# Even and odd heads on different row halves of the array, with the first scores one head ahead

**Profiler page.** One profiled execution on the slowest core, in us unless ns is written; L12 is line 12 of the kernel. 1 busy time (PEld: TensorE's weight loads), 2 busy tenths in 40 slices (PEclk: granted clock), 3 DMA queues, 4 the chain that ended last, 5 costly groups with the idle time before them and its releaser, 6 DMA issues.

```text
span 943.5 us, 25039 instructions
## 1 busy us (share of the span) xinstructions
PE 859.4 (91%) x7652; PEld 508.5 (54%) x7652; DVE 722.6 (77%) x1865; ACT 637.8 (68%) x1384; POOL 263.8 (28%) x412
## 2 busy tenths in 40 slices
PE   3688699999999999999999999999999997878995
PEld 2243355555555555555555565655555554534885
DVE  7675678888888888878787878787978795753666
ACT  2167267787878777777777777777786775646652
POOL 5102413232423233323232322323222122100233
PEclk9999799999999999999999999999999999989998
DMA  5522543435344343534434342534344224120011
GB/s 151 102 64 75 107 71 70 79 61 89 62 82 71 73 79 68 82 69 73 79 69 83 64 88 51 85 66 73 67 85 68 53 53 87 34 35 3 12 40 40
DMA packets 56534, 65.18 MB, mean 69 GB/s; under 512 B 5723, under 2 KB 50396, under 8 KB 51868
## 3 DMA queue, kind: packets, MB, share of 16 engines
q1 hardware_dynamic: 54754, 63.74, 36.1%
q10 hardware_dynamic: 1728, 0.79, 0.4%
HBM read 42.69 MB, written 20.97 MB: 67 GB/s over the span
## 4 chain that ended last, share of the span: by engine, by line
PE 66%; DMA 14%; issue 5%; DVE 5%; ACT 4%; POOL 2%; SPq 1%; DVEq 1%; ACTq 0%; POOLq 0%
PE e_ps L697 18%; PE o_ps L715 17%; PE s_ps L687 15%; DMA qs<-shiftrow 10%; PE miscY L638 4%; DMA ks<-part_scratch 3%; PE miscX L613 3%; ACT probs L814 2%; PE miscX L678 2%; PE miscY L644 2%; PE miscY L625 2%; DVE rowmax L1035 2%; PE miscX L669 1%; DMA part_scratch<-parts 1%; PE o_ps L771 1%
## 5 line engine op out<-in xcount | busy, mean ns | idle before, releaser
L1035 DVE TENSOR_REDUCE rowmax<-s_ps 128x2 f32<-128x512 f32 x768 | 516.4, 686 | 153.7 <-PE s_ps L687 148.3
L814 ACT ACTIVATE probs<-e_ps 128x512 f32<-128x512 f32 x768 | 444.0, 597 | 188.1 <-PE e_ps L697 182.2
L687 PE MATMUL s_ps<-ks,qs 126*128 126x256 bf16 x1536 | 302.8, 279 | 22.4 <-DMA ks<-part_scratch 16.0
L697 PE MATMUL e_ps<-qs,ks 128*128 128x256 bf16 x1536 | 300.3, 278 | 23.2 <-DMA qs<-shiftrow 14.7
L715 PE MATMUL o_ps<-probs,vext 128*32 128x256 f32 x3072 | 247.7, 395 | 0.1
L697 PEld LDWEIGHTS e_ps<-qs,ks 128*128 128x128 bf16 x1536 | 119.4, 99 | 166.2 <-ACT probs L814 94.2
L687 PEld LDWEIGHTS s_ps<-ks,qs 126*128 126x128 bf16 x1536 | 149.9, 100 | 55.9 <-DVE rowmax L1035 18.7
L715 PEld LDWEIGHTS o_ps<-probs,vext 128*32 128x32 f32 x3072 | 60.7, 108 | 82.8 <-issue 77.6
L355 POOL TENSOR_TENSOR rest<-qk,parts 128x512 f32<-128x512 f32 x46 | 54.1, 1176 | 137.3 <-ACT parts L854 137.3
L363 POOL TENSOR_TENSOR parts<-rest,parts 128x512 bf16<-128x512 f32 x46 | 53.2, 1156 | 3.7
L499 POOL TENSOR_SCALAR var_epsa<-mva 128x2 f32<-128x2 f32 x16 | 3.5, 220 | 162.7 <-DVE mva L1086 162.7
(11 more groups left out here) (127 smaller groups left out, 859.0 us busy)
## 6 DMA issues: line engine op xcount, KB each, us to landing
part_scratch<-parts SPq DMA_DIRECT2D x48, 384.0 KB, 2.7
qs<-part_scratch SPq DMA_DIRECT2D x48, 192.0 KB
ks<-part_scratch SPq DMA_DIRECT2D x48, 192.0 KB
qs<-part_scratch SPq DMA_DIRECT2D x48, 128.0 KB
ks<-part_scratch SPq DMA_DIRECT2D x48, 128.0 KB
qs<-part_scratch SPq DMA_DIRECT2D x48, 64.0 KB
ks<-part_scratch SPq DMA_DIRECT2D x48, 64.0 KB
out<-result SPq DMA_DIRECT2D x16, 128.0 KB, 1.8
```

The costliest lines, as they stand in the source:

```text
L687: last = pe.matmul(s_ps[h % 2][:, q * T:(q + 1) * T], qs[r][0:SHIFT, h, q * 128:(q + 1) * 128], ks[r][0:SHIFT, h, :], start=True, stop=True)
L697: last = pe.matmul(e_ps[h % 2][:, q * T:(q + 1) * T], ks[r][:, h, q * 128:(q + 1) * 128], qs[r][:, h, :], start=True, stop=True)
L814: act.activation(probs[:, h, :], e_ps[h % 2][:, :], ACT.Exp).then_inc(e_done, 1)
L1035: dve.tensor_reduce(rowmax[:, h // HALF, :, h % HALF:h % HALF + 1], s_ps[h % 2][:, :].rearrange("p (q n) -> p q n", q=QT), AX_X, ALU.max). ...
```

**Old kernel.**

- time, median of 3 runs: 940.39 us (940.23 to 941.66)
- profiled execution, own time: 945.52 us
- its span: 943.5 us
- granted TensorE clock, mean: 0.979
- TensorE matmuls, busy: 859.4 us (91%), 7652 instructions
- TensorE weight loads: 508.5 us (54%)
- VectorE: 722.6 us (77%), 1865 instructions
- ScalarE: 637.8 us (68%), 1384 instructions
- GpSimd: 263.8 us (28%)

**Reference program.**

```python
# attention block "A", 16 heads of 8 features
q, k, v = (n(x) @ W.T for W in (Wq, Wk, Wv))
attn = softmax(einsum('bqhd,bkhd->bhqk', q, k) / sqrt(128))
x = x + layernorm(einsum('bhqk,bkhd->bqhd', attn, v))
# encoder block on n(x), float32; M = 2 attention modules, "B0" and "B1", 16 heads of 8
n1 = ln1(x)
mha_probs = softmax(mean(n1, axis=1) @ mha_rw + mha_rb)
scores = einsum('mbhtk,mbhsk->mbhts', q, kk) / sqrt(8)
ctx = einsum('mbhts,mbhsk->mbthk', softmax(scores), v)
x1 = x + sum over m of mha_probs[m] * (ctx[m] @ wo[m] + bo[m])
# then ln2, the best 2 of 8 experts of each sequence (gelu between two products), and the outer layernorm
```

**Patch.**

- The stacks `qs` and `ks` hold even heads on partitions 0 to 47 and odd heads on 64 to 111; the two shift rows stand behind them (48, 49 and 112, 113). Both score matmuls contract over 48 or 50 rows of one half in place of 126 or 128. The zero rows, and with them six clears on VectorE at the start, go.
- The stacking takes 12 DMAs for an instance in place of 6, of half the size each, and a half's shift rows take two DMAs in place of one. The order of heads in the projected columns is changed to fit.
- Scores run one head ahead, and they are issued in turn with the shifted scores, matmul by matmul: `shifted_scores(h, 0)`, `scores(h + 1, 0)`, `shifted_scores(h, 1)`, `scores(h + 1, 1)`. At head 15 the scores of head 0 of the next slot's instance are issued.
- In the loop's slots the smaller TensorE work stands only at odd heads, behind their value products; the tables of ScalarE and VectorE are moved by a head or so to fit (their first lines are shown).

```diff
-SHIFT = 126
+STACK = 48
+ROWS = 64
+STACK_ORDER = [HEAD_ORDER[2 * (p % HALF) + p // HALF] for p in range(H)]
...
          ("maxima B0", None, ("B0", 0), None))
+AHEAD = {"maxima A0": ("A", 1), "attend A0": ("A", 2), "maxima B0": ("B1", 0), "B0": ("A", 3), "B1": ("B0", 1), "A": ("B1", 1),
+         "first B0": ("B0", 1), "first B1": ("B1", 1), "second B0": ("B0", 2), "second B1": ("B1", 2)}
...
-    "B0": [(2, "shift1", "B0", 0, "Y"), (2, "mix", "B", -1, "X"), (4, "route", "A", 1, "Y"), (6, "turn1", "A", 2, "X"),
-           (8, "values", "A", 3, "Y"), (11, "shift0", "B1", 0, "Y"), (14, "turn0", "B0", 0, "X")],
-    "B1": [(2, "shift1", "B1", 0, "Y"), (4, "project", "B1", 1, "Y"), (6, "turn1", "B0", 0, "X"),
-           (7, "values", "B0", 1, "Y"), (9, "norm2", "B", -1, "X"), (10, "shift0", "A", 3, "Y"),
-           (11, "context", "B0", 0, "X"), (15, "turn0", "B1", 0, "X")],
-    "A": [(2, "shift1", "A", 3, "Y"), (2, "norm_x", "A", 4, "X"), (6, "project", "A", 4, "Y"),
-          (6, "turn1", "B1", 0, "X"), (7, "values", "B1", 1, "Y"), (10, "shift0", "B0", 1, "Y"),
-          (11, "norm1", "A", 2, "Y"), (12, "context", "B1", 0, "X"), (14, "project", "B0", 2, "Y"),
-          (14, "turn0", "A", 3, "X")],
+    "B0": [(1, "shift1", "B0", 0, "Y"), (3, "mix", "B", -1, "X"), (5, "values", "A", 3, "Y"), (7, "route", "A", 1, "Y"),
+           (7, "turn1", "A", 2, "X"), (9, "shift0", "B1", 0, "Y"), (13, "turn0", "B0", 0, "X")],
+    "B1": [(1, "shift1", "B1", 0, "Y"), (3, "project", "B1", 1, "Y"), (5, "turn1", "B0", 0, "X"), (7, "values", "B0", 1, "Y"),
+           (9, "shift0", "A", 3, "Y"), (9, "norm2", "B", -1, "X"), (11, "context", "B0", 0, "X"), (15, "turn0", "B1", 0, "X")],
+    "A": [(1, "shift1", "A", 3, "Y"), (1, "norm_x", "A", 4, "X"), (5, "project", "A", 4, "Y"), (7, "turn1", "B1", 0, "X"),
+          (7, "values", "B1", 1, "Y"), (9, "shift0", "B0", 1, "Y"), (11, "norm1", "A", 2, "Y"), (11, "context", "B1", 0, "X"),
+          (13, "project", "B0", 2, "Y"), (15, "turn0", "A", 3, "X")],
...
-        qs = [sb(f"qs{i}", [128, H, T], BF16) for i in range(3)]
-        ks = [sb(f"ks{i}", [128, H, T], BF16) for i in range(3)]
+        qs = [sb(f"qs{i}", [128, HALF, T], BF16) for i in range(3)]
+        ks = [sb(f"ks{i}", [128, HALF, T], BF16) for i in range(3)]
...
-        rowmax = sb("rowmax", [128, 2, QT, HALF])
-        shift = sb("shift", [128, 2, QT, 2 * HALF], BF16)
+        rowmax = sb("rowmax", [128, 2, QT, 2, HALF // 2])
+        shift = sb("shift", [128, 2, QT, 2, 2, HALF // 2], BF16)
...
-        scratch = nc.dram_tensor("part_scratch", (3, 6, KD, H, T), BF16, kind="Internal").ap()
+        scratch = nc.dram_tensor("part_scratch", (3, 6, KD, 2, HALF, T), BF16, kind="Internal").ap()
...
-                sp.dma_start(ks[i][SHIFT:SHIFT + 2, :, :], onerow[:, :].rearrange("p (h n) -> p h n", h=H)).then_inc(ones_in, 16)
+                for base in (0, ROWS):
+                    sp.dma_start(ks[i][base + STACK:base + STACK + 2, :, :],
+                                 onerow[:, :].rearrange("p (h n) -> p h n", h=HALF)).then_inc(ones_in, 16)
...
                 alone(sp, passed["sp"])
-                wait(sp, stacked[r], 96 * turn3(kind, k, off))
-                sp.dma_start(scratch[r].rearrange("c d h n -> (d h) c n"), parts[r][:, :, :]).then_inc(parts_out[r], 16)
+                wait(sp, stacked[r], 192 * turn3(kind, k, off))
+                sp.dma_start(scratch[r].rearrange("c d u h n -> (d u h) c n"), parts[r][:, :, :]).then_inc(parts_out[r], 16)
...
                     for dst, first in ((qs, 0), (ks, 6 - n)):
-                        sp.dma_start(dst[r][KD * c:KD * (c + n), :, :],
-                                     scratch[r, first:first + n].rearrange("c d h n -> (c d) h n")).then_inc(stacked[r], 16)
+                        for u in range(2):
+                            sp.dma_start(dst[r][ROWS * u + KD * c:ROWS * u + KD * (c + n), :, :],
+                                         scratch[r, first:first + n, :, u].rearrange("c d h n -> (c d) h n")).then_inc(stacked[r], 16)
...
                 store_parts(0, "A", b)
-                sp.wait_ge(zeroed, 2 * b + 2)
                 stack_heads(0, "A", b)
             sp.wait_ge(onerow_set, 1)
-            sp.wait_ge(zeroed, 6)
             for i in range(3):
...
-                        last = pe.transpose(ps[0:2 * HALF, q * 128:(q + 1) * 128], shift[:, half, q, :], identb[:, :])
+                        last = pe.transpose(ps[0:2 * HALF, q * 128:(q + 1) * 128], shift[:, half, q].rearrange("p u s h -> p (u s h)"), identb[:, :])
...
-            def scores(k, kind, off, h):
-                i, r = place(kind, k, off), ring3(kind, k, off)
-                if h == 0:
-                    pe.wait_ge(stacked[r], 96 * (turn3(kind, k, off) + 1))
-                wait(pe, s_max, 16 * i + h - 1)
-                for q in range(QT):
-                    last = pe.matmul(s_ps[h % 2][:, q * T:(q + 1) * T], qs[r][0:SHIFT, h, q * 128:(q + 1) * 128],
-                                     ks[r][0:SHIFT, h, :], start=True, stop=True)
-                last.then_inc(s_ready, 1)
-            def shifted_scores(k, kind, off, h):
-                i, r = place(kind, k, off), ring3(kind, k, off)
-                if h % HALF == 0:
-                    pe.wait_ge(shift_in[h // HALF], 16 * (i + 1))
-                wait(pe, e_done, 16 * i + h - 1)
-                for q in range(QT):
-                    last = pe.matmul(e_ps[h % 2][:, q * T:(q + 1) * T], ks[r][:, h, q * 128:(q + 1) * 128],
-                                     qs[r][:, h, :], start=True, stop=True)
-                last.then_inc(e_ready, 1)
+            def scores(k, kind, off, h, q):
+                i, r, base = place(kind, k, off), ring3(kind, k, off), ROWS * (h % 2)
+                if q == 0:
+                    if h == 0:
+                        pe.wait_ge(stacked[r], 192 * (turn3(kind, k, off) + 1))
+                    wait(pe, s_max, 16 * i + h - 1)
+                last = pe.matmul(s_ps[h % 2][:, q * T:(q + 1) * T], qs[r][base:base + STACK, h // 2, q * 128:(q + 1) * 128],
+                                 ks[r][base:base + STACK, h // 2, :], start=True, stop=True)
+                if q == QT - 1:
+                    last.then_inc(s_ready, 1)
+            def shifted_scores(k, kind, off, h, q):
+                i, r, base = place(kind, k, off), ring3(kind, k, off), ROWS * (h % 2)
+                if q == 0:
+                    if h % HALF == 0:
+                        pe.wait_ge(shift_in[h // HALF], 32 * (i + 1))
+                    wait(pe, e_done, 16 * i + h - 1)
+                last = pe.matmul(e_ps[h % 2][:, q * T:(q + 1) * T], ks[r][base:base + STACK + 2, h // 2, q * 128:(q + 1) * 128],
+                                 qs[r][base:base + STACK + 2, h // 2, :], start=True, stop=True)
+                if q == QT - 1:
+                    last.then_inc(e_ready, 1)
...
             def run_slot(k, name, attend, maxima, last):
+                if name in ("maxima A0", "maxima B0"):
+                    for q in range(QT):
+                        scores(k, *maxima, 0, q)
                 for h in heads_of(attend, maxima, last):
-                    if attend and real(k, attend[1]):
-                        shifted_scores(k, *attend, h)
-                    if maxima and real(k, maxima[1]):
-                        scores(k, *maxima, h)
+                    for q in range(QT):
+                        if attend and real(k, attend[1]):
+                            shifted_scores(k, *attend, h, q)
+                        if h < H - 1 and maxima and real(k, maxima[1]):
+                            scores(k, *maxima, h + 1, q)
+                        if h == H - 1 and name in AHEAD and real(k, AHEAD[name][1]):
+                            scores(k, *AHEAD[name], 0, q)
                     if h in (1, 3) and last and real(k, last[1]):
...
                     pe.wait_ge(row3_in, 16 * 3)
-                if slot[0] == "maxima A0":
-                    pe.wait_ge(zeroed, 6)
                 if slot[0] == "attend A0":
-                    pe.wait_ge(ones_in, 16 * 3)
+                    pe.wait_ge(ones_in, 16 * 6)
                     pe.wait_ge(const_in, 16 * 7)
...
                 act.wait_ge(shift_ps, 2 * i + half + 1)
-                wait(act, shift_in[half], 16 * i)
+                wait(act, shift_in[half], 32 * i)
                 ps = misc["Y"][:, :].bitcast(BF16)
...
                 i = place(kind, k, off)
-                top = SHIFT
                 act.wait_ge(shift_out, 2 * i + half + 1)
-                act.dma_start(qs[ring3(kind, k, off)][top:top + 2, half * HALF:(half + 1) * HALF, :],
-                              shiftrow[:, half, :]).then_inc(shift_in[half], 16)
+                for u in range(2):
+                    act.dma_start(qs[ring3(kind, k, off)][ROWS * u + STACK:ROWS * u + STACK + 2, half * 4:(half + 1) * 4, :],
```

(62 more changed lines are left out.)

**Predicted.** TensorE was taken to set the loop's pace, with VectorE also near the bound after the change; 1.2 us off each of some 45 slots (54 us) plus 4 us of clears took 940 to 882 us, range 858 to 914.

**Effect.** Slower: a run takes 8.6% more time than it did.

| | before | after |
|---|---|---|
| time, median | 940.31 us (4 runs, 936.85 to 941.66) | 1020.09 us (4 runs, 1018.9 to 1024.57) |
| ratio, 95% interval | | 1.0862 (1.0824 to 1.0899) |
| span of the profiled execution | 943.5 us | 1018.6 us |
| granted TensorE clock, mean | 0.979 | 0.904 |
| PE busy | 859.4 us (91%) | 847.9 us (83%) |

The change made the kernel 80 us slower. TensorE is less busy, no other engine has much more work, and every engine is idle for a larger share.

What follows compares the result with a forecast made beforehand.

Steps and rivals of the forecast that it cites:

- The score matmuls of opposite row halves overlap in pairs, up to 3.5 us a slot: In a loop slot, 64 score matmuls take about 7 us; overlapping in pairs gives TensorE back up to 3.5 us.
- Extra changes of mode cost about 0.6 us a slot: In each loop slot, extra changes of mode around the moved work cost TensorE about 0.6 us.
- VectorE's 13.8 us then bounds the slot, with stalls of 1.6 us: 15.4 us: In a loop slot, TensorE's work falls to about VectorE's 13.8 us; stalls of about 1.6 us make 15.4 us.
- 16.6 us a slot: Length of one loop slot of 16 heads before the change, taken as about 16.6 us.
- The clock was taken as unchanged: The prediction has no term for a change of TensorE's clock.
- Moving the smaller work costs only mode changes: In the loop's slots, the moved work was charged only about 0.6 us a slot, for extra changes of mode.
- About 4 us of the clears at the start: At the start, six clears of 1.76 us go, of which perhaps 4 us lie on the path.
- The strongest way to the other side: no overlap, 960 us: Rival: score matmuls keep 0.11 us each, mode changes add 0.6 us in 45 slots; about 960 us; chance of slower 0.08.

**Why the prediction was wrong.**

The forecast was 882 us (858 to 914), a gain of 58 us; the change cost 80.

**The main cause: with the scores one head ahead, and issued in turn with the shifted scores, TensorE waits for VectorE's row maxima, and ScalarE's exp waits behind it.** The order alone, on the old full-row stacks and with the clock at its old level, cost 54 us (993.3 against 939.5) and lengthened a step of the loop (three slots) from 48.9 to 52.3 us. The changed kernel with row maxima over a quarter of the keys took 949 us, 71 less than the 1020 with whole ones, while the same cut in the kernel before saved 7; part of the 71 is clock, which rose from 0.904 to 0.93. The weight loads of the scores waited 49.6 us for the maxima in 400 us of the loop, where it had been 0.6, and 25.8 with the order alone. Before, the shifted scores of head h + 1 stood behind scores of head h, which need the maximum of head h - 2; now the second of them also stands behind scores of head h + 2, which need the maximum of head h. So a late VectorE now also holds up ScalarE's exp: in one place of the trace a score matmul starts at 456.44 us after 0.88 us for the row maximum, the shifted score behind it at 456.45, and the exp that waits for this one only at 456.77.

**A second cause is the clock**, which fell with the half rows: by an estimate from the traces, below, some 1.5 to 3.3 of the 5.7 us by which a step grew.

Step by step:

- *The score matmuls of opposite row halves overlap in pairs, up to 3.5 us a slot.* Right. Pairs start within 0.01 us, and eight with the change to the value products take 0.54 us where they took about 0.98, so 0.44 us on each of eight pairs of heads of a slot. The Trainium skill, "TensorE: Matmul & The Clock Gate", section "The mechanism", has matmuls on different row groups run at the same time with starts about 4 ns apart. The trace agrees as far as its 10 ns resolve.
- *Extra changes of mode cost about 0.6 us a slot.* About right for half rows among the old places of the smaller work. The Trainium skill, "TensorEngine Tiling (Array Packing)", section "Key Properties", says that a change of tiling mode drains the engine. The traces agree that a change costs about 0.1 us: from two score matmuls to a smaller piece of work 0.31 us passed on half rows and 0.22 on full rows. With the row halves alone a step at full clock took 51.1 us in place of 48.9, which is 0.7 us a slot; the doubled loads are in this too.
- *VectorE's 13.8 us then bounds the slot, with stalls of 1.6 us: 15.4 us.* This is the step that failed: the stalls were mis-sized, as no wait behind them was looked at. The forecast has 41.4 us of TensorE's work and 4.8 of stalls in a step, 46.2 in all. Measured were 54.58, of which TensorE was busy 46.3 and idle 8.3. The work itself was forecast well, as a step at full clock of the changed kernel with short maxima has 41.8 us of it; the idle time and the lower clock were not. VectorE is busy only 78% of the time (157 of 200 us), so it isn't the bound by its work; the waits of the engines for each other are. Even with VectorE's reduces cut to 93 of 200 us for all its work, a step at full clock took 48.4 us, and the kernel doesn't beat the old one: the waits for ScalarE's exp are left, and no run took those away.
- *16.6 us a slot.* A little too long: eleven steps of the kernel before took 538.0 us, 16.3 a slot. From 16.3 to the forecast's 15.4 it is 0.9 us, or 41 us in 45 slots in place of 54.
- *The clock was taken as unchanged.* That was the second miss. The mean fell from 0.979 to 0.904, and in the repeating steps the B0 slot (the first of three) runs at 0.81, at the lower of the two levels (1.2 in place of 2.4 GHz) for part of it. In the profiled executions all four kernels on full rows stood at 0.979 to 0.987, also those with more gaps in TensorE's work (188 of 200 us busy with the order alone); the five on half rows stood at 0.826 to 0.95. So the half rows, which come with twice the loads, let the clock fall, not the gaps alone. With them alone, order and tables of before, the kernel took 1074 to 1141 us, and one kind of slot took 29.15 us at 0.50 and 17.29 us at 1.00. In the changed kernel, a late B0 slot at 1.00 took 15.73 us where the others at 0.81 took 17.59; in the kernel before the same late slot is 0.3 us shorter than the others. And TensorE can't have lost more than 0.19 of 17.59 us, 3.3 us, by the clock. So the clock's share of the 5.7 us a step is an estimated 1.5 to 3.3 us, and 2.4 to 4.2 us are left, which the waits explain; the order alone, at full clock, added 3.4. Filler matmuls raised the clock to 0.95, but with their own work the kernel was 32 us slower.
- *Moving the smaller work costs only mode changes.* Wrong. The moved tables alone cost 35 us (974.5), with the clock at 0.986: pieces moved a head earlier wait on the spot, such as the transposes of the shifts for VectorE (14.6 us in 400, against 0.7). Together with row halves and the new order they help instead: without them that kernel took 1057 us, with them 1020. The parts don't add up (135 us or more, 54 and 35 us alone, 80 together).
- *About 4 us of the clears at the start.* In line with the trace: the first exp starts at 41.7 us in place of 45.1.
- *The strongest way to the other side: no overlap, 960 us.* The wrong rival. The overlap came, and the loss came from waits and the clock.

**What to carry to other kernels.**

When a change shortens the bounding engine's work, write out for each in-order instruction which result it waits for and how many stages back that is; a lead that brings the wait nearer, or puts another engine's input behind it, can cost more than the work saved. Before counting the gain from matmuls on half the rows, look at the granted clock with the half rows alone. A table of work that is tuned for one order of waits has to be timed again with another, as its cost can change sign. When the waits of an engine are summed, a wait of its weight load and the wait of the matmul behind it are one and the same time.

**What the runs showed of the hardware.**

- The granted clock was 0.50 for whole slots in which TensorE was busy without a gap, when its score matmuls contracted over 48 to 50 rows; over 126 and 128 rows, with less busy time (188 of 200 us), a kernel kept 0.983. The same half-row work also ran at 1.00 for many slots of the same execution.
- The kernel with the row halves alone spread over 67 us in four runs (1074 to 1141), where the others stayed within 13; within one execution, equal slots took 29.15 and 17.29 us.
- Two matmuls of 256 columns on opposite row halves started together (427.42 and 427.42 us), and the next pair 0.12 us later, about the 0.11 us of one.
- From score matmuls to a full-row transpose 0.31 us passed when the scores were on half rows, and 0.22 when they were on full rows.
